# A graph layer: attention row spread by products, source weights in halves, later transposes, the one-hot ahead of the gathered rows

**Trace summary.** How to read it: one execution, slowest core, us unless ns; L and a number is a source line. 1 busy time by engine, 2 the same in 40 slices (tenths; PEclk the granted TensorE clock), 3 DMA queues, 4 the chain that set the end, 5 groups by cost and what they waited for, 6 DMA issues and landing times. The chain is left out here.

```text
span 1855.7 us, 23888 instructions
## 1 busy us (share of the span) xinstructions
PE 1557.8 (84%) x6588; PEld 1113.7 (60%) x6589; DVE 1301.6 (70%) x2734; ACT 499.6 (27%) x1201; POOL 964.8 (52%) x1021
## 2 busy tenths in 40 slices
PE   4999990777787887888888889888988898699998
PEld 3987770444455555565655566666666666466665
DVE  7466999667666767766767676766665655755996
ACT  2743330322222232322223222211111110333222
POOL 0633006577777777777777777757666671000000
PEclk9999995798889899999999999999999999899999
DMA  9965765344444443434433344324333330101000
GB/s 364 416 243 218 260 241 178 90 108 108 108 107 105 108 108 105 108 103 108 107 100 105 105 107 105 104 74 106 95 92 97 91 93 14 49 1 52 18 28 27
DMA packets 77526, 220.61 MB, mean 119 GB/s; under 512 B 30476, under 2 KB 37691, under 8 KB 71211
## 3 DMA queue, kind: packets, MB, share of 16 engines
q0 software_dynamic: 47552, 130.52, 26.2%
q1 hardware_dynamic: 25035, 53.43, 8.3%
q10 hardware_dynamic: 4896, 36.18, 4.7%
HBM read 165.86 MB, written 54.21 MB: 119 GB/s over the span
## 5 line engine op out<-in xcount | busy, mean ns | idle before, releaser
L708 POOL DMA_INDIRECT rows_mem<-features,feat_idx x945 | 897.3, 950 | 479.7 <-issue 279.1
L1066 PE MATMUL psum<-rows_mem,work 128*128 128x260 f32 x2760 | 746.0, 412 | 89.1 <-DVE rows_mem L805 49.4
L1066 PEld LDWEIGHTS psum<-rows_mem,work 128*128 128x128 f32 x2760 | 524.5, 200 | 231.6 <-DVE rows_mem L805 71.4
L805 DVE TENSOR_TENSOR rows_mem<-rows_mem,psum 128x3900 f32<-128x3900 f32 x63 | 264.2, 4194 | 0.0
L573 PE MATMUL psum<-rows_mem 128*128 128x260 f32 x960 | 223.0, 387 | 3.4 <-DVE rows_mem L254 3.3
L819 DVE SCALAR_TENSOR_TENSOR work<-psum,block_base,dst_f 128x1920 f32<-128x1920 f32 x92 | 201.4, 2214 | 18.5 <-issue 18.1
L573 PEld LDWEIGHTS psum<-rows_mem 128*128 128x128 f32 x960 | 180.3, 192 | 29.9 <-DVE rows_mem L254 3.7
L760 DVE TENSOR_TENSOR lin<-rows_mem,er 128x60 f32<-128x60 f32 x63 | 16.8, 267 | 205.9 <-DMA rows_mem<-features,feat_idx 152.8
L1114 PE MATMUL psum<-work,misc 128*128 128x512 f32 x240 | 118.8, 618 | 4.5
L1413 PE MATMUL psum<-xft,w 128*128 128x384 f32 x320 | 110.2, 504 | 8.3 <-ACT hid L1371 7.8
L1424 PE MATMUL psum<-w,hid 128*128 128x256 f32 x480 | 111.6, 386 | 0.0
(11 more groups left out here) (209 smaller groups left out, 1714.4 us busy)
## 6 DMA issues: line engine op xcount, KB each, us to landing
features<-rows_mem ACTq DMA_DIRECT2D x30, 1040.0 KB, 5.0
heads_of_runs<-work SPq DMA_DIRECT2D x1, 15120.0 KB, 62.3
work<-heads_of_runs SPq DMA_DIRECT2D x9, 1680.0 KB, 8.5
rows_mem<-features,feat_idx POOLq DMA_INDIRECT x945, 2.8
x_res<-in_x SPq DMA_DIRECT2D x3, 1280.0 KB, 9.5
out<-y_all SPq DMA_DIRECT2D x5, 640.0 KB
acc<-in_edges SPq DMA_DIRECT2D x1, 2362.5 KB, 53.4
rows_mem<-in_conv ACTq DMA_DIRECT2D x2, 1040.0 KB, 14.0
```

Source lines behind the costliest of these rows:

```text
L708: pool.indirect_dma_start(out=rows[0:real, u, c], out_offset=None, in_=features, in_offset=bass.IndirectOffsetOnAxis(ap=feat_idx[0:real, n ...
L805: dve.tensor_tensor(row4, row4, hc(ex).rearrange("p h c -> p c h").unsqueeze(3).to_broadcast([P, CHUNK_COLS, HEADS, HEAD_COLS]), ALU.mult) ...
L1066: last = nc.tensor.matmul(psum[:, bank, 0:ROW], onehot[:, z, c], rows[:, u, c], start=(c == 0), stop=(c == CHUNK_COLS - 1))
```

**Starting point.**

| what | page of the profile before |
|---|---|
| time of the profiled execution | 1857.8 us, its span 1855.7 us |
| busy share of the span | PE 84%, DVE 70%, ACT 27%, POOL 52% |
| gather issue, line 708, x945 | 897.3 us, 950 ns each; idle before 479.7 us, of it 279.1 us "issue" |
| one-hot, line 819, x92 | 201.4 us, 2214 ns each |
| scaling of a chunk's rows, line 805, x63 | 264.2 us, 4194 ns each |
| VectorE idle before line 760, the first use of gathered rows | 205.9 us, of it 152.8 us for the gather |
| feature matmuls, line 573, x960 | 223.0 us, 387 ns each |

**Task.**

```python
xn = _layernorm(x, axis=-1)
# graph attention: 8 relations, 4 heads of 64
feat_all = jnp.einsum('ni,rhid->rnhd', xn, conv_weights)
feat_src_e = feat_all[edge_type, edge_src]
feat_dst_e = feat_all[edge_type, edge_dst]
el = jnp.sum(feat_src_e * attn_l[edge_type], axis=-1)
er = jnp.sum(feat_dst_e * attn_r[edge_type], axis=-1)
e = jax.nn.leaky_relu(el + er, negative_slope=LEAKY_SLOPE)
m = jax.ops.segment_max(e, edge_dst, num_segments=N_NODES)
ex = jnp.exp(e - m[edge_dst])
denom = jax.ops.segment_sum(ex, edge_dst, num_segments=N_NODES)
alpha = ex / denom[edge_dst]
h = jax.ops.segment_sum(alpha[..., None] * feat_src_e, edge_dst, num_segments=N_NODES)
x = x + h.reshape(N_NODES, OUT_FEAT) + h_bias + _L0_mix_ref(xn)  # linear attention, 8 heads
x = x + _L0_ffn_ref(_layernorm(x, axis=-1))  # feed-forward on the chosen half of the tokens
```

**Modification.** The left attention row is loaded into one partition (8 KB instead of a broadcast of 1 MB) and spread over the partitions by four products with a row of ones, into PSUM. The source weights are formed in two halves, the first before the statistics of x; x comes in parts of 6 and 24 tiles instead of three of 10. The tiles that carry the destination logits are tiles 2 to 6 instead of 1 to 5, ScalarE's second square root stands before tile 2, and the products that shift the node starts follow tile 7 instead of 8. The row searches, the two copies of the edge columns and the slots of the found rows change places. The next tile's transposes follow relation 3 instead of 1. In the edge loop the next chunk's one-hot is built before VectorE waits for that chunk's rows, and extra blocks get a semaphore of their own.

```diff
         LOGITS = RELS * HEADS
-        X_PARTS = 3
-        PART_TILES = NODE_TILES // X_PARTS
+        SEARCH_PARTS = 3
+        PART_TILES = NODE_TILES // SEARCH_PARTS
         ER_TILES = 3
         ER_GROUPS = NODE_TILES // ER_TILES
-        STATIC_TILES, SHIFT_AFTER = 10, 8
+        STATIC_TILES, SHIFT_AFTER, ER_FROM = 10, 7, 2
         PAIRS_OF_RELS = RELS // 2
         ER_XT, ER_BANK, KEEP_BANK, KIND_BANK = 6, 7, 7, 6
         LOW_KINDS = 4
-        EARLY_SEARCH = 5
+        EARLY_SEARCH = 3
+        X_SPLIT = (0, 6, NODE_TILES)
+        ATTN_BANKS = (2, 6)
         marks = {}
...
@@ -239,22 +241,31 @@
 
             then(dve.memset(zeros, 0.0))
             marks["zeros"] = done[0]
-            dve.wait_ge(const_ready, 8)
+            dve.wait_ge(const_ready, 9)
             dve.wait_ge(row_first_in, 16)
             then(dve.tensor_copy(row_first, row_first_i))
             search_rows(0, EARLY_SEARCH)
 
+            dve.wait_ge(attn_psum, 1)
+            dve.wait_ge(conv_in[0], 16)
+            dve.wait_ge(conv_in[1], 16)
+
+            def src_weights(h):
+                hs = slice(h * LOGITS // 2, (h + 1) * LOGITS // 2)
+                attn_l = psum[:, ATTN_BANKS[h]:ATTN_BANKS[h] + 2, :].rearrange("p b (h d) -> p (b h) d", d=HEAD_DIM)
+                for k in range(2):
+                    then(dve.tensor_tensor(prod[:, hs], conv[:, k, hs, 0:HEAD_DIM], attn_l, ALU.mult))
+                    then(dve.tensor_reduce(conv[:, k, hs, HEAD_DIM], prod[:, hs], AX.X, ALU.add))
+                marks["src weights %d" % h] = done[0]
+
+            src_weights(0)
             dve.wait_ge(x_in[0], 16)
-            stats(0, PART_TILES)
+            stats(0, X_SPLIT[1])
             marks["variance 0"] = done[0]
-            dve.wait_ge(attn_in[0], 16)
-            for k in range(2):
-                dve.wait_ge(conv_in[k], 16)
-                then(dve.tensor_tensor(prod, conv[:, k, :, 0:HEAD_DIM], attn[:, 0], ALU.mult))
-                then(dve.tensor_reduce(conv[:, k, :, HEAD_DIM], prod, AX.X, ALU.add))
-                if k == 0:
-                    norm_factors(0, PART_TILES, 1)
-            marks["src weights"] = done[0]
+            norm_factors(0, X_SPLIT[1], 1)
+            src_weights(1)
+            search_rows(EARLY_SEARCH, PART_TILES)
+            rows_to_gather(0)
             dve.wait_ge(attn_in[1], 16)
             for k in range(2):
                 then(dve.tensor_tensor(prod, conv[:, k, :, 0:HEAD_DIM], attn[:, 1], ALU.mult))
@@ -262,36 +273,35 @@
             marks["dst weights"] = done[0]
 
...
             dve.wait_ge(x_in[1], 16)
-            dve.wait_ge(x_in[2], 16)
-            stats(PART_TILES, NODE_TILES)
+            stats(X_SPLIT[1], NODE_TILES)
             marks["variance 1"] = done[0]
-            search_rows(EARLY_SEARCH, PART_TILES)
-            rows_to_gather(0)
-            norm_factors(PART_TILES, NODE_TILES, 2)
-            for j in range(1, X_PARTS):
-                search_rows(j * PART_TILES, (j + 1) * PART_TILES)
-                rows_to_gather(j)
+            search_rows(PART_TILES, 2 * PART_TILES)
+            rows_to_gather(1)
+            norm_factors(X_SPLIT[1], NODE_TILES, 2)
+            search_rows(2 * PART_TILES, NODE_TILES)
+            rows_to_gather(2)
+
+            for j in range(SEARCH_PARTS):
+                dve.wait_ge(rows_found[j], 16 * PART_TILES)
+                for t in range(j * PART_TILES, (j + 1) * PART_TILES):
+                    row = found[:, (t + 2 * PART_TILES) % NODE_TILES]
+                    last = dve.tensor_scalar(row, row, node_id[:, t:t + 1], None, ALU.is_lt, ALU.add, accum_out=below[:, t:t + 1])
+                then(last)
+            then(dve.scalar_tensor_tensor(first_f[:], row_of[:], float(SEARCH_ROW), below[:], ALU.mult, ALU.add))
+            marks["firsts"] = done[0]
+
+            dve.wait_ge(shift_psum, 1)
+            then(dve.scalar_tensor_tensor(absent[:], psum[:, KIND_BANK, 0:NODE_TILES], -0.5, first_f[:], ALU.add, ALU.is_lt))
+            then(dve.scalar_tensor_tensor(first_f[:], absent[:], float(2 * EDGES_PAD), first_f[:], ALU.mult, ALU.add))
+            then(dve.tensor_copy(scatter_idx[:], first_f[:]))
+            marks["scatter"] = done[0]
+
 
             dve.wait_ge(flat_in, 16)
             then(dve.tensor_copy(start_idx[:], flat[:, 0, 0:1]))
             marks["start"] = done[0]
             dve.tensor_tensor(keep, flat[:, 0], flat[:, 1], ALU.is_equal)
             then(dve.tensor_copy(kind_f, flat[:, 2]))
...
         def setup_sync(sp):
+            sp.dma_start(attn[0:1, 0], a["attn_l"].rearrange("(o h d) -> o h d", o=1, d=HEAD_DIM)).then_inc(attn_in[0], 16)
             sp.dma_start(row_first_i, a["row_first"].partition_broadcast(P)).then_inc(row_first_in, 16)
-            sp.dma_start(x_res[:, 0:PART_TILES], a["x"][:, 0:PART_TILES]).then_inc(x_in[0], 16)
-            sp.wait_ge(attn_in[0], 16)
+            ts = slice(0, X_SPLIT[1])
+            sp.dma_start(x_res[:, ts], a["x"][:, ts]).then_inc(x_in[0], 16)
             for k in range(2):
                 sp.wait_ge(conv_in[k], 16)
-            for j in range(1, X_PARTS):
-                ts = slice(j * PART_TILES, (j + 1) * PART_TILES)
-                sp.dma_start(x_res[:, ts], a["x"][:, ts]).then_inc(x_in[j], 16)
+            sp.dma_start(attn[:, 1], a["attn_r"].partition_broadcast(P)).then_inc(attn_in[1], 16)
+            ts = slice(X_SPLIT[1], NODE_TILES)
+            sp.dma_start(x_res[:, ts], a["x"][:, ts]).then_inc(x_in[1], 16)
...
             pool.memset(from_first[:], 0.0).then_inc(const_ready, 1)
+            pool.memset(ones_b[:], 1.0).then_inc(const_ready, 1)
...
-                pool.indirect_dma_start(out=found[:, t], out_offset=None, in_=a["dst_rows"],
+                pool.indirect_dma_start(out=found[:, (t + 2 * PART_TILES) % NODE_TILES], out_offset=None, in_=a["dst_rows"],
...
-            act.dma_start(attn[:, 0], a["attn_l"].partition_broadcast(P)).then_inc(attn_in[0], 16)
             for k in range(2):
                 act.dma_start(conv[:, k], a["conv"][k]).then_inc(conv_in[k], 16)
-            act.dma_start(attn[:, 1], a["attn_r"].partition_broadcast(P)).then_inc(attn_in[1], 16)
...
-                if g * ER_TILES + ER_TILES > PART_TILES:
+                if g * ER_TILES + ER_TILES > X_SPLIT[1]:
...
-                    if q == 1 and ahead:
+                    if q == 2 and ahead:
...
-                if t == 2:
-                    root(1, PART_TILES, NODE_TILES)
...
-            root(0, 0, PART_TILES)
+            root(0, 0, X_SPLIT[1])
             act.wait_ge(setup_done, marks["norm 0"])
             norm(0, 0)
             evacuate(0, 0)
+            for t in range(ER_FROM):
+                tile(t, t % 2, t // 2, True)
             er_norm(0)
-            tile(0, 0, 0, True)
-            for t in range(1, ER_GROUPS // 2 + 1):
-                tile_with_logits(t, t % 2, 2 * t - 2, t == ER_GROUPS // 2)
-            for t in range(ER_GROUPS // 2 + 1, STATIC_TILES):
+            root(1, X_SPLIT[1], NODE_TILES)
+            for t in range(ER_FROM, ER_FROM + ER_GROUPS // 2):
+                tile_with_logits(t, t % 2, 2 * (t - ER_FROM), t + 1 == ER_FROM + ER_GROUPS // 2)
+            for t in range(ER_FROM + ER_GROUPS // 2, STATIC_TILES):
                 tile(t, t % 2, t // 2, True)
...
-            pe.wait_ge(const_ready, 8)
+            pe.wait_ge(const_ready, 9)
+            pe.wait_ge(attn_in[0], 16)
+            attn_row = attn[0:1, 0].rearrange("o h d -> o (h d)")
+            for j in range(4):
+                last = nc.tensor.matmul(psum[:, ATTN_BANKS[j // 2] + j % 2, :], ones_b[:], attn_row[:, j * 512:(j + 1) * 512], start=True, stop=True)
+            last.then_inc(attn_psum, 1)
...
+                    if g is None and isinstance(t, int) and t == 0 and r == RELS // 2:
+                        pe.wait_ge(setup_done, marks["src weights 1"])
...
-                    if r == 1 and ahead:
+                    if r == 3 and ahead:
                         transposes(t + 1, 1 - u)
 
             transposes(0, 0)
-            pe.wait_ge(setup_done, marks["src weights"])
+            pe.wait_ge(setup_done, marks["src weights 0"])
             for t in range(STATIC_TILES):
-                tile(t, t % 2, True, 2 * t - 2 if 1 <= t <= ER_GROUPS // 2 else None)
+                tile(t, t % 2, True, 2 * (t - ER_FROM) if 0 <= t - ER_FROM < ER_GROUPS // 2 else None)
                 if t == SHIFT_AFTER:
...
-                def one_hot(z, t, b, u):
+                def one_hot(z, t, b, u, signal=onehot_ready):
 
                     iota = psum[:, SUMS + u, IOTA_AT:IOTA_AT + P]
                     dve.scalar_tensor_tensor(onehot[:, z], iota.unsqueeze(1).to_broadcast([P, CHUNK_COLS, P]),
                                              block_base[:, ds(b, 1)],
                                              dst_f[:, ds(t * CHUNK_COLS, CHUNK_COLS)].unsqueeze(2).to_broadcast([P, CHUNK_COLS, P]),
```

(47 more changed lines are left out.)

**Effect.** The kernel now needs 0.59% less time.

The changed kernel takes 1843.9 us (median of 6 runs, 1838.8 to 1848.0) beside 1853.1 us for the kernel before: ratio 0.9941, 95% interval 0.9924 to 0.9957, 9.2 us less. It is faster, as forecast, but by 9 us and not by 23; 1843.9 lies just inside the upper end of the range given. The profiled execution was the slowest of the six.

A forecast was written before the change was run, and what follows sets the result against it. Bounds: in set-up the feature table's store before gathers and VectorE's last scan before the edge loop; later gathers, at times held up by TensorE. 9 + 12 + 2 = 23 us less gives 1829 us, range 1813 to 1844.

The forecast's parts named there:

- a sooner end of set-up: Set-up: table and first gather about 10 us sooner, scatters some 9 us sooner, so the edge loop starts about 9 us sooner.
- 12 us from the edge loop: Edge loop, where TensorE held GpSimd up (61.9 us): carries come up to 2 us sooner, 12 us gained.
- its last chunks: End of the edge loop: 2 us gained in the last chunks.
- the one-hot fits into VectorE's wait for rows: Edge loop: the one-hot, 2.2 us, fits into VectorE's wait for rows, 3.4 us per chunk.
- where it pays: Edge loop: no gain while gathers pace it; gain where TensorE held GpSimd up, 61.9 us in the stretch.
- the rival, later maxima: Late chunks: one-hot delays maxima 2.2 us in some 20 chunks, +44 us against 15 gained, 1881 us; slower 0.07.
- The start: Set-up: feature matmuls, which began at 28.11 us, estimated to begin at 21 us, 7 us sooner.
- ScalarE's new wait ahead of tile 2: Set-up: ScalarE stands still after tile 1 to about 46 us for the second variance; 7 us shrink to 4 or 5.
- the shift follows tile 7 instead of 8: Set-up: shifting after tile 7 instead of 8 starts the scatters some 9 us sooner, and VectorE's scans must follow.
- The later transposes: Set-up, plain tiles: later transposes remove a wait of 0.29 us per tile, about 6 us.

**Why the prediction was wrong: the edge loop paid as forecast, set-up gave back all of its earlier start.**

The forecast was 1829 us, 23 us less, from three terms: 9 us from a sooner end of set-up, 12 us from the edge loop, 2 us from its last chunks. Measured were 9.2 us less, 1843.9 us. The main cause of that gain is the next chunk's one-hot, built before VectorE waits for that chunk's rows: with its new place alone the kernel took 1841.25 us (12.3 us less than before, ratio 0.9915, interval 0.9883 to 0.9947), while all the changes of set-up without it took 1852.15 us (ratio 0.9986, interval 0.9971 to 1.0002).

**Right: the one-hot fits into VectorE's wait for rows.** VectorE's idle time before the first use of gathered rows fell from 205.9 to 79.2 us, with the one-hots still 2.2 us each. The forecast 12 and 2 us for the loop came out as 12.3 us. The 12 was taken from TensorE's 13.7 us of waits for the carries (maxima of runs, handed on from one partition to the next) between 480 and 1500 us. That path is not shown, so the good fit is in part luck: with the old order of the loop on the new set-up, TensorE's waits for the carries were 5.1 us in this stretch and not 13.7, and GpSimd's waits for a slot were 58.2 us all the same (61.9 in the kernel before, 46.2 with the one-hot moved alone).

**Half right: where it pays.** The forecast put the gain wherever GpSimd waits for a slot. It lies in the middle of the loop, in chunks 28 to 47, some of which touch a second block of 128 destinations and need a second one-hot: there two one-hots, 4.3 us, stood between the maxima and the scan that forms the carries, TensorE freed the slot late, and GpSimd's next gather stalled by 0.5 to 2.5 us. Those stalls fell from 12.4 to 0.8 us (the old order on the new set-up has 9.1 us). In the last 15 chunks, where the stalls are largest, they fell only from 43.5 to 38.9 us (40.2 us with the old order on the new set-up), so what holds the slots there is mostly something else; no run took that apart.

**Not seen: the rival, later maxima.** The strongest way to the other side was that late in the loop the rows have landed already, so that the one-hot would delay the maxima by 2.2 us in some 20 chunks. TensorE's wait for the maxima did grow, from 40.5 us in 13 waits to 45.7 us in 19 between 480 and 1500 us, 5 us and not the 44 us priced, and the loop gained all the same.

**Wrong: the set-up term, 9 us.** The start was nearly right: feature products began at 22.26 us where 21 was estimated and 28.11 us was the time before, 5.9 us sooner. The step that failed is how much of it survives ScalarE's new wait ahead of tile 2, for the second square root, which needs the statistics of tiles 6 to 29. The forecast saw that wait and even its end (46 us estimated, 47.99 us measured), but charged it only 2 to 3 us. It cost 7.5 us, more than the whole earlier start: from the store of tile 1 to its own, tile 2 took 20.7 us, and 13.3 us where the wait was taken out by moving the square root inside tile 2. (The tiles after it, with the same work, took 11.2 us, so tile 2 lost 9.5 us in all; the other 2.0 us were not forecast either.) ScalarE stood for 5.5 us, TensorE ran dry for 4.4 us behind it, and its granted clock was then 0.86 on average from 48 to 72 us (1.00 before), with twelve logit products taking 2.74 us instead of the 1.42 us that the kernel before shows for them. Tile 2 was stored at 61.22 us, where the kernel before shows 61.73 us. A sooner start did not help ahead of this wait: in a profile in which tile 1 was stored 1.5 us sooner still (the new set-up with the old order of the loop), tile 2 was stored at 61.38 us.

**Not forecast: a second wait, ahead of tile 6.** A tile that carries destination logits takes 11.2 us, a plain one 7.2 to 7.4 us. That tiles 2 to 6 carry them now and not 1 to 5 costs nothing by tile 6, since tile 1 became plain. But tile 6 took 16.7 us: ScalarE waited 2.64 us for an older store of the table, TensorE stood idle for 1.91 us, and its granted clock was 0.50 from 101 to 105 us. These 5.5 us over the usual 11.2 were not in the forecast at all. Tile 0 was stored 6.0 us sooner than before; less the 9.5 us of tile 2 and the 5.5 us of tile 6 that makes 9.0 us later, and tile 6 was stored 8.8 us later (111.64 against 102.81 us). How large this second loss is differs between executions: 1.1 us in the profile of the new set-up with the old order of the loop.

The forecast had the node starts shifted 9 us sooner, because the shift follows tile 7 instead of 8. One tile less, 7.2 us, only made up for most of that loss: the shift came at 118.80 instead of 117.53 us. The scatters and the scans follow it, and the scans, after which VectorE enters the edge loop, ended at 326.3 instead of 323.8 us. The later transposes did pay, and more than forecast: 0.6 us per tile in the loop over the last 20 tiles (7.3 us instead of 7.9), some 11 us in all where about 6 was forecast, so the feature table ended 3 us sooner (last store issued at 280.1 instead of 283.1 us). But the scans, not the table, end last.

**Shown by undoing the wait.** With the square root moved inside tile 2, just ahead of the norms that need it, and VectorE's norm factors ahead of its next row search, tile 2 was stored at 52.20 us, the node starts were shifted at 105.96 us, the scans ended at 313.8 us, and the kernel took 1837.4 us: 16 us less than before and 6.5 us less than the changed kernel. Its four runs (1829.1 to 1841.6 us) overlap the changed kernel's six (1838.8 to 1848.0 us), and its interval against the kernel before, 0.9852 to 0.9941, has its upper end where the changed kernel's estimate lies. So that the wait held set-up up is shown by the stores and the scans, while its price in the kernel's time is known only roughly. The same holds for what set-up is worth without the wait: its scans end 10.0 us sooner than before, 8.3 us sooner than with the one-hot alone, and the medians of these two kernels differ by 3.9 us.

**What to carry to other kernels.**

Work that needs nothing of a transfer belongs ahead of the wait for it; what it is worth shows where another engine waits for what used to stand behind it, not in the idle time that it fills (here 127 us of idle time filled, 12 us gained). When a stage is begun sooner, follow each in-order queue to its first wait on something that was not moved: an earlier start is worth only what passes that wait. Where two chains must both end, price the one that ends last.

**What the runs showed of the hardware.**

TensorE's clock: in the changed kernel TensorE stood idle for 4.4 us up to 49.59 us, in the middle of set-up. From 49.5 to 54 us the granted clock was 0.50, the lower of its two levels (1.2 GHz), and from 56 to 60 us 1.00, the upper (2.4 GHz). With the square root moved inside tile 2 the stretch from 48 to 72 us had no such gap and showed 1.00 throughout. Shorter gaps were followed by the lower level too: 1.91 us of idle time up to 99.44 us, then 0.50 from 101 to 105 us; with the square root moved, 1.42 us up to 105.12 us, then 0.50 from 107 to 109 us. After a gap of 0.83 us up to 98.53 us, in the kernel with the new set-up and the old order of the loop, the clock showed 1.00 from 98.5 to 104 us.

A full DMA: in the changed kernel the DMA engines were busy all the time from 24 to 98 us (share 1.00 to 1.01, 413 GB/s). The search's 30 row gathers landed 10.0 us after issue (median), where the edge loop's gathers land 2.8 us after issue; the last was issued at 79.36 us, and VectorE went on with its rows at 98.29 us. The table's stores issued before 110 us landed 10.9 us after issue, all 30 in the median 5.0 us, and one of them held ScalarE until 98.53 us. The Trainium skill, page "Trainium Kernel Development and Optimization", section "Key Constraints", says that DMAs issued from the SyncE, ScalarE and GpSimd queues all run on the same 16 DMA engines and interleave. The trace agrees: transfers of all three queues, among them a zero fill of 15120 KB that took 72.0 us, were under way at once in this stretch, and the engines' share stayed at 1.00 to 1.01.
